# Weights laid out per partition in DRAM, zeros stored in eight parts, expert weights read once as f32

**Profiler page.** One profiled execution on the slowest core, in us unless ns is written; L12 is line 12 of the kernel. 1 busy time (PEld: TensorE's weight loads), 2 busy tenths in 40 slices (PEclk: granted clock), 3 DMA queues, 4 the chain that ended last, 5 costly groups with the idle time before them and its releaser, 6 DMA issues.

```text
span 1153.4 us, 14496 instructions; the slowest of 8 cores (1108.2 to 1153.4 us)
## 1 busy us (share of the span) xinstructions
PE 916.5 (79%) x4610; PEld 431.6 (37%) x4610; DVE 479.3 (42%) x804; ACT 416.9 (36%) x707; POOL 148.2 (13%) x201
## 2 busy tenths in 40 slices
PE   1676787630977987989193968996999998999998
PEld 0132343310433433434040545553444443444443
DVE  3779779730598675224030224422430221012200
ACT  3372573820647356463000246752410131003200
POOL 4200001100012000120046000015520010001000
PEclk9997888975898998999596989998999999999999
DMA  8992144798437956999983544379992399419010
GB/s 156 197 182 36 38 110 74 138 152 157 73 74 138 174 127 135 185 191 182 273 316 116 115 109 117 111 152 190 195 195 75 108 195 182 116 73 131 16 55 37
DMA packets 104218, 155.55 MB, mean 135 GB/s; under 512 B 7632, under 2 KB 81616, under 8 KB 103120
## 3 DMA queue, kind: packets, MB, share of 16 engines
q0 software_dynamic: 67920, 80.77, 44.5%
q1 hardware_dynamic: 34496, 73.72, 22.0%
q10 hardware_dynamic: 1728, 0.14, 0.1%
HBM read 180.04 MB, written 49.81 MB: 199 GB/s over the span
## 4 chain that ended last, share of the span: by engine, by line
PE 55%; DVE 11%; issue 11%; DMA 9%; another core or an unknown queue 6%; ACT 5%; ACTq 1%; DVEq 0%; POOL 0%; SPq 0%; POOLq 0%
PE pbank L629 20%; PE pbank L591 13%; DMA xsr<-xs_d 3%; DMA gb<-he_d,p2i 3%; PE pbank L501 3%; PE pbank L533 3%; PE pbank L621 2%; PE pbank L659 2%; PE pbank L676 2%; PE pbank L562 2%; PE pbank L473 2%; DMA upb<-upT 2%; DVE yab L878 2%; DVE xv L842 2%
## 5 line engine op out<-in xcount | busy, mean ns | idle before, releaser
L629 PE MATMUL pbank<-dn,upq 128*128 128x512 bf16 x1024 | 233.1, 385 | 41.7 <-DMA dn<-downT 24.2
L591 PE MATMUL pbank<-y2f,upb 128*128 128x512 bf16 x1024 | 228.6, 384 | 4.0 <-DMA upb<-upT 2.9
L629 PEld LDWEIGHTS pbank<-dn,upq 128*128 128x128 bf16 x1024 | 100.8, 99 | 169.7 <-issue 53.1
L1393 ACT ACTIVATE upq<-pbank 128x512 bf16<-128x512 f32 x128 | 75.9, 596 | 243.1 <-PE pbank L591 228.4
L591 PEld LDWEIGHTS pbank<-y2f,upb 128*128 128x128 bf16 x1024 | 100.6, 99 | 126.4 <-issue 11.5
L972 DVE TENSOR_TENSOR upq<-upq 128x512 bf16<-128x512 bf16 x128 | 52.1, 425 | 135.9 <-ACT upq L1393 131.3
L1111 DVE TENSOR_TENSOR x1b<-x1b,pbank 128x512 f32<-128x512 f32 x32 | 21.7, 687 | 161.7 <-PE pbank L629 152.6
L878 DVE TENSOR_TENSOR_SCAN yab<-ekv,c_sab,adec 128x512 f32<-128x512 bf16 x64 | 78.2, 1263 | 24.5 <-ACT inv L1325 24.5
L473 PE MATMUL pbank<-xk,wk 128*128 128x512 bf16 x256 | 70.0, 420 | 6.1 <-DVE xk L842 6.1
L1523 POOL DMA_DIRECT2D upb<-upT x32 | 29.0, 910 | 356.1 <-PE pbank L591 211.1
L501 PE MATMUL pbank<-xv,wv 128*128 128x512 bf16 x256 | 71.0, 425 | 1.7 <-DVE xv L842 1.7
(11 more groups left out here) (165 smaller groups left out, 1072.9 us busy)
## 6 DMA issues: line engine op xcount, KB each, us to landing
upb<-upT POOLq DMA_DIRECT2D x32, 1024.0 KB
xres<-x SPq DMA_DIRECT2D x18, 512.0 KB, 7.1
x_d<-xres SPq DMA_DIRECT2D x16, 512.0 KB, 5.8
dn<-downT POOLq DMA_DIRECT2D x8, 1024.0 KB, 28.8
x1b<-x_d SPq DMA_DIRECT2D x16, 512.0 KB
out<-x1b SPq DMA_DIRECT2D x16, 512.0 KB, 2.6
xt<-x SPq DMA_DIRECT2D x14, 512.0 KB, 8.1
xs_d<-zeros SPq DMA_DIRECT2D x1, 5888.0 KB, 50.1
```

The lines of the kernel that those rows point to most:

```text
L591: last = pe.matmul(pb[n % 4][:], upb[gi % 4][:, c, ts(l, 128)], y2f[:, c, :], start=(c == 0), stop=(c == NCH - 1))
L629: last = pe.matmul(pb[4 + m % 4][:], upq[:, ds, ts(T % 4, 128)], dn[ds // 4][:, ds % 4, ts(h)], start=(kind == "x2" and ds == 0), stop=(ds ...
L1393: s.activation(upq[:, n % 32, :], pb[n % 4][:], AF.Relu).then_inc(a_up, 1)
```

**Timings so far.**

| what | value |
|---|---|
| time, median of 3 runs | 1158.56 us (1151.55 to 1160.77) |
| the profiled execution | 1155.1 us, span of its slowest core (core 4) 1153.4 us |
| spans of the eight cores | 1108.2 to 1153.4 us |
| TensorE busy | 916.5 us, 79% |
| VectorE, ScalarE, GpSimd busy | 42%, 36%, 13% |
| bytes written by this core's DMA engines | 155.55 MB in 104218 packets, 81616 of them counted as under 2 KB |
| HBM read, written | 180.04 MB, 49.81 MB |
| x tile from issue to landing, median | 8.1 us |
| zeros from issue to landing | 50.1 us |
| first and last matmul group of the down projection before the experts | 572.33 us to 653 us |

**Reference program.**

```python
x = x + attn(layernorm(x))    # k, v, r projections, WKV scan, Wo
x = x + ffn(layernorm(x))
...
# ffn
scores = sigmoid(xf @ gate.T)          # group-limited top 2 of 8
lat = xf @ fc1_w.T                     # 1024 -> 512
he = relu2(xs @ w1[e].T) @ w2[e].T     # 512 -> 512 -> 512, rows sorted by expert
routed = comb @ fc2_w.T                # 512 -> 1024
shared = relu2(xf @ up_w.T) @ down_w.T # 1024 -> 4096 -> 1024
return routed + shared
```

**Modification.** The host writes every weight so that what one partition takes in a load lies contiguous in DRAM (for `wk` 8 x 256 f32, for `up` 8 x 512, for `down` 4 x 1024, for an expert matrix 4 x 512). The zeros are stored in eight parts of 736 KB, one after each of the first eight stores of x1, from an input of 32 rows of 23.5 KB. The 16 conversions of expert matrices to bf16 copies in DRAM are gone; `w1a` and `w2a` are loaded from the f32 weights at the place where the copies were read.

```diff
     x = din("x", [S, D])
-    wT = {n: din(n, [D, D]) for n in ("wkT", "wrT", "wvT", "woT")}
-    gateT = din("gateT", [D, NE])
-    fc1T = din("fc1T", [D, DL])
-    fc2T = din("fc2T", [DL, D])
-    upT = din("upT", [D, DS])
-    downT = din("downT", [DS, D])
-    w1T = din("w1T", [NE, DL, DL])
-    w2T = din("w2T", [NE, DL, DL])
+
+
+    wT = {n: din(n, [4, 128, 8, 256]) for n in ("wkT", "wrT", "wvT")}
+    woT = din("woT", [128, 8, 1024])
+    gateT = din("gateT", [128, 8, NE])
+    fc1T = din("fc1T", [128, 8, DL])
+    fc2T = din("fc2T", [128, 4, D])
+    upT = din("upT", [8, 128, 8, 512])
+    downT = din("downT", [8, 128, 4, 1024])
+    w1T = din("w1T", [NE, 128, 4, DL])
+    w2T = din("w2T", [NE, 128, 4, DL])
...
-    zeros = din("zeros", [128, 512], BF16)
+    zeros = din("zeros", [32, NXS * 2], BF16)
...
-    w1_b = nc.dram_tensor("w1_b", [NE, 128, 4, 512], BF16).ap()
-    w2_b = nc.dram_tensor("w2_b", [NE, 128, 4, 512], BF16).ap()
...
         for T in range(3):
             load_xres(T)
         for t in range(TBN + 1):
-            if t == 2:
-                sp.dma_start(out=xs_d.rearrange("(n p) l -> p n l", p=128),
-                             in_=zeros.unsqueeze(1).broadcast_to(
-                                 [128, 2 * NBLK, 512])
-                             ).then_inc(d_zero, 16)
             if t + 1 < TBN:
                 for i in range(4):
                     if 4 * t + i + 6 < NT:
@@ -362,6 +356,11 @@
                     store_x1(T)
                     if T + 3 < NT:
                         load_xres(T + 3)
+                    if t <= 2:
+
+                        sp.dma_start(out=xs_d[ts(T, NXS // 8), :].rearrange(
+                                         "(p n) l -> p (n l)", p=32),
+                                     in_=zeros).then_inc(d_zero, 16)
                 store_y2(t - 1)
...
             for n, dst in (("wk", wk), ("wr", wr), ("wv", wv)):
                 g.dma_start(out=dst[:, :, ts(h, 256)],
-                            in_=wT[n + "T"].rearrange("(c p) e -> p c e",
-                                                      p=128)[:, :, ts(h, 256)]
+                            in_=wT[n + "T"][h]
                             ).then_inc(d_w[n][h], 16)
...
-        g.dma_start(out=wo[:], in_=wT["woT"].rearrange("(c p) e -> p c e",
-                                                       p=128)
+        g.dma_start(out=wo[:], in_=woT
                     ).then_inc(d_wo, 16)
-        g.dma_start(out=gw[:], in_=gateT.rearrange("(c p) e -> p c e", p=128)
+        g.dma_start(out=gw[:], in_=gateT
                     ).then_inc(d_gw, 16)
-        g.dma_start(out=fc1s[:], in_=fc1T.rearrange("(c p) l -> p c l", p=128)
+        g.dma_start(out=fc1s[:], in_=fc1T
                     ).then_inc(d_fc1, 16)
-        usrc = upT.rearrange("(c p) (g e) -> g p c e", p=128, g=8)
-        dsrc = downT.rearrange("(q j p) e -> q p j e", p=128, q=8)
-        w1src = w1T.rearrange("e (l p) i -> e p l i", p=128)
-        w2src = w2T.rearrange("e (i p) l -> e p i l", p=128)
-
-        cv = []
-        for i in range(8):
-            cv += [("w1", w1_b[i], w1src[i]), ("w2", w2_b[i], w2src[i])]
-
         def load_up(gi):
             if gi >= 4 and gi // 4 != 2:
                 g.wait_ge(t_up, 4 * (gi - 3))
-            g.dma_start(out=upb[gi % 4][:], in_=usrc[gi % 8]
+            g.dma_start(out=upb[gi % 4][:], in_=upT[gi % 8]
                         ).then_inc(d_up[gi % 4], 16)
 
         def load_dn(q):
-            g.dma_start(out=dn[q][:], in_=dsrc[q]).then_inc(d_dn, 16)
+            g.dma_start(out=dn[q][:], in_=downT[q]).then_inc(d_dn, 16)
...
             ln_var(k, T)
-            if 5 <= n < 21:
-                name, dst, src = cv[n - 5]
-                g.dma_start(out=dst, in_=src).then_inc(d_cv[name], 16)
         load_up(7)
         load_dn(4)
...
-        g.wait_ge(d_cv["w1"], 16 * NE)
         g.wait_ge(v_ro, NG)
         g.wait_ge(t_lat, NT)
-        g.dma_start(out=w1a[:], in_=w1_b.rearrange("e p l i -> p e (l i)")
+        g.dma_start(out=w1a[:], in_=w1T.rearrange("e p l i -> p e (l i)")
                     ).then_inc(d_w1, 16)
-        g.wait_ge(d_cv["w2"], 16 * NE)
         g.wait_ge(t_up, 32)
         g.wait_ge(a_nrm[1], NT)
         for i in range(3):
             g.wait_ge(d_x1st[i], 16 * (6, 5, 5)[i])
         g.wait_ge(d_y2st, 16 * TBN)
-        g.dma_start(out=w2a[:], in_=w2_b.rearrange("e p i l -> p e (i l)")
+        g.dma_start(out=w2a[:], in_=w2T.rearrange("e p i l -> p e (i l)")
                     ).then_inc(d_w2, 16)
 
 
         g.wait_ge(v_idx, 1)
         g.wait_ge(d_lat, 32)
-        g.wait_ge(d_zero, 16)
+        g.wait_ge(d_zero, 16 * 8)
...
-        g.dma_start(out=fc2s[:], in_=fc2T.rearrange("(l p) d -> p l d", p=128)
+        g.dma_start(out=fc2s[:], in_=fc2T
                     ).then_inc(d_fc2, 16)
...
+    for n, key in (("wkT", "L0_attn_Wk"), ("wrT", "L0_attn_Wr"),
+                   ("wvT", "L0_attn_Wv")):
+        w[n] = f(arr(key).T.reshape(8, 128, 4, 256).transpose(2, 1, 0, 3))
+    w["woT"] = f(arr("L0_attn_Wo").T.reshape(8, 128, D).transpose(1, 0, 2))
+    w["gateT"] = f(arr("L0_ffn_gate").T.reshape(8, 128, NE
+                                                ).transpose(1, 0, 2))
+    w["fc1T"] = f(arr("L0_ffn_fc1_w").T.reshape(8, 128, DL
+                                                ).transpose(1, 0, 2))
+    w["fc2T"] = f(arr("L0_ffn_fc2_w").T.reshape(4, 128, D
+                                                ).transpose(1, 0, 2))
+    w["upT"] = f(arr("L0_ffn_up_w").T.reshape(8, 128, 8, 512
+                                              ).transpose(2, 1, 0, 3))
+    w["downT"] = f(arr("L0_ffn_down_w").T.reshape(8, 4, 128, D
+                                                  ).transpose(0, 2, 1, 3))
+    for n, key in (("w1T", "L0_ffn_w1"), ("w2T", "L0_ffn_w2")):
+        w[n] = f(arr(key).transpose(0, 2, 1).reshape(NE, 4, 128, DL
+                                                     ).transpose(0, 2, 1, 3))
...
-    w["zeros"] = np.zeros((128, 512), dtype=ml_dtypes.bfloat16)
+    w["zeros"] = np.zeros((32, NXS * 2), dtype=ml_dtypes.bfloat16)
```

More of the change, by code:

```diff
@@ L230, in build_program @@
     t_lat, a_lat = sem("t_lat"), sem("a_lat")
-    d_rc, d_zero, d_cv = sem("d_rc"), sem("d_zero"), {
-        n: sem("d_cv_" + n) for n in ("w1", "w2")}
+    d_rc, d_zero = sem("d_rc"), sem("d_zero")
     d_y2, d_dn, d_fc2 = sem("d_y2"), sem("d_dn"), sem("d_fc2")
@@ L1637, in _prep_inputs, with arr @@
     w = {}
[L1638 to L1648, removed]
+    def arr(key):
+        return np.asarray(ins[key])
+    for n, key in (("wkT", "L0_attn_Wk"), ("wrT", "L0_attn_Wr"),
[15 more added lines that the diff above has]
+                                                     ).transpose(0, 2, 1, 3))
     for nm, key in (("tdcm", "L0_attn_time_decay"),
```

**Effect.** Run time went down by 5.1%.

| what | before | after |
|---|---|---|
| time, median of 10 runs each | 1155.97 us (1146.22 to 1162.71) | 1095.57 us (1091.94 to 1100.35) |
| ratio, 95% interval | | 0.9485 (0.9447 to 0.9524) |
| the profiled execution, span of its slowest core | 1155.1 us, 1153.4 us | 1092.85 us, 1091.1 us |
| bytes written by the DMA engines, packets | 155.55 MB, 104218 | 147.15 MB, 55305 |
| TensorE busy | 916.5 us | 916.2 us |

The kernel is 60.4 us faster (1155.97 - 1095.57). TensorE does the same work; all of it is idle time gone.

The account below looks back on a forecast made before the run. Attention was taken to be stopped by SyncE's queue, and TensorE to wait for down weights with the DMA engines full. 38 + 5 + 8 - 3 = 48 us off 1158.6 gave about 1110 us, range 1090 to 1132.

Parts of the forecast that it names:

- Zeros, 38 us: Attention, SyncE's queue: ScalarE idles 46.42 us behind the 5888 KB zeros; about 8 us of the wait stays, 38 go.
- the lowered clock behind the stop: Attention: less idling leaves fewer matmuls at a lowered granted clock behind the stop, another 5 us gained.
- the eight parts hide: Attention: the eight parts of zeros, about 6 us each, are paced by the stores of x1 and should mostly hide.
- Layouts, 8 us: Up and down weight loads: contiguous reads may win back a third of TensorE's 24.20 us wait for down weights, 8 us.
- The late f32 read, 3 us lost: w1 and w2 read late as f32: 17 us more ahead of the scatter, mostly slack before the experts; 3 us charged.
- The dropped conversions: Attention: the conversions dropped there took DMA time that nothing waited for; gain 0.

**Why the prediction was right, and which step failed.**

The forecast was 1110 us, range 1090 to 1132; the kernel takes 1095.57. The way and the main cause were right, the gain was 12 us short: 48 forecast (38 + 5 + 8 - 3), 60.4 measured. The step that failed is the price of nothing on the 16 dropped conversions.

The main cause of the gain is the end of one stop: the one store of 5888 KB of zeros stood in SyncE's queue ahead of two x tiles, and ScalarE idled 42 to 46 us for the first on every core. With the store in eight parts elsewhere and nothing else changed the kernel took 1115.76 us, 38 less than before; with the parts put back to that place in the otherwise changed kernel it took 1127.40, 32 more than after.

- Zeros, 38 us and 5 for the lowered clock behind the stop: near, 38 measured alone, 31 of them in attention (the clock's part was not measured apart; on core 4 the granted clock was 0.66 from 285 to 300 us, right behind the stop). Of the wait 8 us were to remain; 10 to 15 do when the zeros alone are moved, and 0.7 to 1.8 in the full change. That difference belongs to the dropped conversions, below: with them put back into the changed kernel the wait is 10 to 17 us again. That the eight parts hide, as forecast, is so only without the conversions.
- Layouts, 8 us: right in kind, the size was off. The forecast took a third of the wait for down weights; the layouts alone take nearly all of it (medians 16.4 to 2.3 us), the stage falls from 111.0 to 97.1 us, and the kernel from 1154.06 to 1142.05 (9 to 21 us by undisturbed runs). The pieces in DRAM were cut into 67920 packets; 25168 for the same bytes hold the DMA engines 13% less. My reading is that a backlog that is waited for only at its end gives back the whole of what its transfers save, up to the wait.
- The late f32 read, 3 us lost and most of it slack: right for the end, and in the rates (192 GB/s forecast for f32, 193 to 206 measured; 310 without conversion, 329 to 351 measured). With the expert weights given as bf16 the stage before the experts is 8 us shorter on the stalled cores and 23 on the others, and the time 1091.94. The slack was not what the forecast took it for. The scatter of the latent rows stands behind these reads on all cores, but on four of them the matmuls of the down projection come one by one, with gaps, for about as long.
- The dropped conversions, "took DMA time that nothing waited for: 0": this step failed. With 16 dead conversions put into the changed kernel it took 1123.60 us, 28 more. With conversions and bf16 tail both back it took 1110.66, 15 more; the bf16 tail spares up to 8 of the 28, and the rest of the gap is attention, which was 7 us shorter there (430.1 against 437.1) for no reason that I can show; the two kernels ran on different chips. The dead conversions ran beside the y2 store and the x tile at the turn of a block, and beside a y2 store later on. I looked for an engine that waits for the copies, found none, and didn't ask whose transfers share the DMA engines with them. On one core whose transfers of SyncE's queue are issued at the same moments with and without the dead conversions, the wait for the x tile is 10.12 us with them and 1.57 without. On the other cores they also push a part of the zeros against the y2 store, so the 28 us are the price in this kernel and not that of the conversions' traffic alone. With the zeros alone moved the DMA share of core 0 from 230 to 240 us, where the x tile is due, is still 1.00; in the full change it is 0.65.

The parts add up roughly: 38 for the zeros alone, 12 for the layouts alone, 15 for the third part put in last make 65, and the whole is 60.4. Zeros and layouts together, with the conversions kept, give 43 (1154.06 - 1110.66), not 50. Neither gap is clear of the noise (runs of one kernel lie 6 to 11 us apart), but the second has a trace: in that kernel VectorE waits 4 to 16 us for the y2 store, which neither the kernel before nor the one with the zeros alone does. The wait is longest (12 to 16 us) on the four cores where a part of zeros is issued 0.6 to 0.7 us ahead of that store, and shortest (3.98) where it is 7.8 us ahead; the quicker up loads may crowd the store too. No run isolates either.

**What to carry to other kernels.**

A bulk transfer that nothing needs for long belongs in pieces behind transfers that have slack, never ahead of one that an engine is about to wait for; its size and shape matter less than its place. A transfer that no one waits for is not free: price it by what else is under way at that moment, on any queue, above all the small ones that an engine waits for (here 28 us for 16 dead conversions). A background transfer can also shift what stands in the awaited transfer's own queue, as the conversions did with the parts of zeros. When work is moved out of a stage, look at both ends: conversions out of attention gave up to 28 us, and the f32 reads took up to 8 back, since the scatter is queued behind them.

**What was not expected of the hardware.**

- f32 weights converted on the way land at 193 to 206 GB/s counted as written (bf16), and bf16 ones at 329 to 351 GB/s in the same place, with the DMA engines full in both.
- In every profiled execution the four cores of one die issue matmuls of the down projection one by one while the scatter is being issued: on core 4 before from 608 to 631 us, on core 7 after from 551 to 583, with gaps of 1 to 3 us that add up to 10 to 35 us on most of these cores. It was cores 4 to 7 in the kernels before and after and in the two kernels with dead conversions and with bf16 given, and cores 0 to 3 in the other four. Those two ran on one chip and the four on another; on which chip the profiles of before and after were taken is not recorded. This makes the third stage about 20 us longer wherever the scatter isn't late anyhow (86.7 against 63.7 us before), and mostly puts the slowest core on that die. The records name no releaser, and no run here looked for the cause; it stays open.
